# Attention with mixture of experts: attention outputs transposed into their own accumulator bank instead of the score ring

**Trace summary.** One profiled execution on the slowest core, in us unless ns is written; L12 is line 12 of the kernel. 1 busy time (PEld: TensorE's weight loads), 2 busy tenths in 40 slices (PEclk: granted clock), 3 DMA queues, 4 the chain that ended last, 5 costly groups with the idle time before them and its releaser, 6 DMA issues.

```text
span 974.2 us, 24194 instructions
## 1 busy us (share of the span) xinstructions
PE 886.2 (91%) x9354; PEld 453.7 (47%) x9355; DVE 818.1 (84%) x1609; ACT 659.1 (68%) x988; POOL 327.7 (34%) x346
## 2 busy tenths in 40 slices
PE   3879699979989999999999999998999999999996
PEld 2664333333424343433424333348999993434343
DVE  7989989988999999999999999996665658999333
ACT  6740057767777777778777777775555558888984
POOL 4760000100000344433367750003444443666300
PEclk9785579999999999999999999999999999999999
DMA  8699610843035440404123040321222218301011
GB/s 201 216 291 326 108 17 4 254 7 60 6 59 172 86 91 29 92 29 82 51 36 55 12 63 5 60 18 59 62 65 65 65 53 204 84 3 47 4 45 44
DMA packets 73379, 78.62 MB, mean 81 GB/s; under 512 B 19825, under 2 KB 52646, under 8 KB 73046
## 3 DMA queue, kind: packets, MB, share of 16 engines
q1 hardware_dynamic: 64472, 59.41, 27.1%
q0 software_dynamic: 8464, 17.58, 6.1%
q10 hardware_dynamic: 346, 0.28, 0.1%
HBM read 44.60 MB, written 32.65 MB: 79 GB/s over the span
## 4 chain that ended last, share of the span: by engine, by line
PE 56%; DVE 35%; issue 5%; DMA 2%; ACT 2%; SPq 0%; POOL 0%; DVEq 0%; ACTq 0%
DVE half_max L1096 26%; PE ps L1413 20%; PE ps L1345 13%; PE ps L1506 7%; PE ps L1515 6%; DVE xn L940 2%; PE ps L1354 2%; PE ps L1392 2%; PE ps L1367 2%; ACT work L849 1%; DVE half_max L1106 1%; DVE stats L926 1%; PE ps L1320 1%; DMA max_dram<-max_parts 1%; PE ps L1499 1%
## 5 line engine op out<-in xcount | busy, mean ns | idle before, releaser
L1096 DVE TENSOR_REDUCE half_max<-ps 128x1 f32<-128x512 f32 x948 | 592.0, 683 | 39.3 <-PE ps L1354 21.3
L849 ACT ACTIVATE work<-ps 128x1024 f32<-128x1024 f32 x512 | 495.9, 1021 | 151.6 <-PE ps L1376 88.9
L1345 PE MATMUL ps<-kf,qf 60*128 60x512 bf16 (+4 forms) x1392 | 258.1, 313 | 33.4 <-DVE half_max L1096 21.3
L1413 PE MATMUL ps<-work,vg 128*32 128x512 f32 x2048 | 274.6, 608 | 0.8 <-ACT work L849 0.8
L1345 PEld LDWEIGHTS ps<-kf,qf 60*128 60x128 bf16 x1392 | 71.0, 93 | 297.3 <-DVE half_max L1096 270.0
L1367 PE MATMUL ps<-qf,kf 63*128 63x512 bf16 (+4 forms) x1536 | 175.1, 307 | 5.2 <-DMA qf<-max_dram 3.3
L691 POOL TENSOR_TENSOR attn<-out_cols,recip 128x128 f32<-128x128 f32 x31 | 12.9, 417 | 395.8 <-DVE recip L1124 395.7
L900 ACT ACTIVATE work<-ps,bias_cols 128x128 f32<-128x128 f32 x284 | 81.2, 368 | 64.2 <-PE ps L1506 64.2
L720 POOL DMA_INDIRECT token_y<-slot_out,slot_homes x71 | 68.3, 962 | 98.9 <-DVE slot_out L1230 96.2
L1376 PE MATMUL ps<-ahead_sb,diag 64*128 64x64 f16 x1536 | 80.5, 190 | 0.0
L1506 PE MATMUL ps<-work 128*128 128x128 f32 x568 | 76.5, 278 | 1.7 <-DVE work L1215 1.7
(11 more groups left out here) (158 smaller groups left out, 712.8 us busy)
## 6 DMA issues: line engine op xcount, KB each, us to landing
qf<-q_dram SPq DMA_DIRECT2D x64, 192.0 KB
kf<-k_dram SPq DMA_DIRECT2D x32, 192.0 KB
slot_x<-picked POOLq DMA_DIRECT2D x1, 4608.0 KB, 18.3
slot_in<-slot_x SPq DMA_DIRECT2D x71, 64.0 KB, 1.7
xn<-in_L_attn_x SPq DMA_DIRECT2D x8, 512.0 KB, 5.0
vg<-v_dram SPq DMA_DIRECT2D x16, 236.0 KB, 7.4
v_dram<-work POOLq DMA_DIRECT2D x3, 944.0 KB, 8.6
w_sb<-in_L_ffn_w SPq DMA_DIRECT2D x1, 2048.0 KB, 9.5
```

The costliest lines, as they stand in the source:

```text
L849: nc.scalar.activation(probs[:, at % SLOTS, 2 * pair:2 * pair + 2, :].rearrange("p h q -> p (h q)"), ps[:, 2 * pair:2 * pair + 2, :].rearr ...
L1096: reduce(half_max[:, hg % 2, qt * GH + h, half:half + 1], ps[:, bank, :], AX.X, ALU.max).then_inc(s_free, 1)
L1345: m = mm(bank[:, a - first:z - first], qf[rows, hg, pair, BEFORE if past else AFTER, qt * P:(qt + 1) * P], kf[rows, hg, pair, a:z], start= ...
L1413: i = mm(ps[32 * h:32 * h + 32, O_BANK, :], vg[:, hg, col:col + 32], probs[:, at % SLOTS, h, :], start=kt == 0, stop=kt == KT - 1)
```

**Starting point.**

| what | before |
|---|---|
| time, median of 3 runs (lowest to highest) | 977.57 us (977.43 to 978.45) |
| the profiled execution: its own time, and its span | 976.06 us, 974.2 us |
| mean granted TensorE clock, share of full speed | 0.957 |
| busy, share of the span: TensorE matmul | 886.2 us, 91% |
| VectorE | 818.1 us, 84% |
| ScalarE | 659.1 us, 68% |
| GpSimd | 327.7 us, 34% |
| chain of work that ended last, by engine | TensorE 56%, VectorE 35%, issue 5%, DMA 2%, ScalarE 2% |

**Reference program.**

```python
xn = _layernorm(x)
qkv = (xn @ Wqkv + bqkv).reshape(B, L, 3, 16, 8)
scores = einsum('bqhd,bkhd->bhqk', q, k) / sqrt(8) + slopes * -abs(pos_q - pos_k)
probs = softmax(scores, axis=-1)
s = einsum('bhqk,bkhd->bqhd', probs, v).reshape(B, L, D) @ Wout + bout
# the other branch, on the same xn: layer norm, top-2 routing, gelu experts
g = silu(sum over the two experts of w_e * (gelu(xn2 @ w1_e + b1_e) @ w2_e + b2_e) + xn)
out = x + s * g
```

**Patch.** The transposes of a finished half now go into bank 4 itself instead of a bank of the score ring, with two semaphores of their own: `o_turned` (transposes done) and `o_taken` (ScalarE has copied them out). ScalarE takes them between the two exponentials of the step rather than behind both. In that step (kt = 0) TensorE's order is now scores, transposes, scores, values, where it was scores, values, transposes, scores; the values wait for `o_taken`. The ring has two fills less for each group of heads. The last half of all, at the end of the kernel, still goes through the ring.

```diff
--- before.py
+++ after.py
@@ -298,6 +298,7 @@
         s_ps, s_free, e_free = sem("s_ps"), sem("s_free"), sem("e_free")
         max_ready, max_step, parts_ready = sem("max_ready"), sem("max_step"), sem("parts_ready")
         o_free, recip_ready = sem("o_free"), sem("recip_ready")
+        o_turned, o_taken = sem("o_turned"), sem("o_taken")
         attn_ready = sem("attn_ready")
         slot_in_done = [sem(f"slot_in_done{i}") for i in range(4)]
         slot_turned, slot_t_ready = sem("slot_turned"), sem("slot_t_ready")
@@ -330,7 +331,7 @@
         ROUTE_FILLS = 2
 
         FILLS_0 = 2 * AHEAD_UNITS + 1 + 4
-        BATCH_FILLS = HG * (2 * UNITS + 1 + 2)
+        BATCH_FILLS = HG * (2 * UNITS + 1)
         MOE_AT = B - 1
         MAXIMA_AT = 9
 
@@ -408,13 +409,11 @@
                 return [("output", B - 1, 1), ("turn", B - 1, 1), ("multiply", B - 1, 1)]
             return [PROJECT_AT[step]] if last and step in PROJECT_AT else []
 
-        def fills_of(n, first, last, routing):
+        def fills_of(n, last, routing):
 
             at = n % STEPS
             pair = pair_at(at, last)
             fills = [("score0", "D"), ("score1", "D")] if pair else []
-            if output_at(at, first):
-                fills.append(("output", "A"))
             if ranks_at(at, routing) is not None:
                 fills.append(("rank", "D"))
             if pair:
@@ -427,7 +426,7 @@
 
             at, reads = {}, [before]
             for n in ns:
-                for name, reader in fills_of(n, n == 0, last, routing):
+                for name, reader in fills_of(n, last, routing):
                     at[n, name] = start + len(reads) - 1
                     d, a = reads[-1]
                     reads.append((d + (reader == "D"), a + (reader == "A")))
@@ -832,19 +831,19 @@
                 nc.scalar.activation(neg_max[:], ps[0:GH * KT, bank, 0:P], ACT.Identity, scale=-1.0)
                 nc.scalar.activation(max_parts[:, 0, :], ps[0:GH * KT, bank, 0:P], ACT.Identity, scale=-1.0).then_inc(e_free, 1)
 
-            def take_outputs(b, k, nth, half):
-
-                act.wait_ge(s_ps, b * BATCH_FILLS + k + 1)
+            def take_outputs(nth, half):
+
+                act.wait_ge(o_turned, nth + 1)
                 if not (isinstance(nth, int) and nth < 2):
                     act.wait_ge(attn_ready, nth - 1)
-                o = ps[:, score_bank(k), :].rearrange("p (t h c) -> p t h c", t=KT // 2, h=GH)
+                o = ps[:, O_BANK, :].rearrange("p (t h c) -> p t h c", t=KT // 2, h=GH)
                 nc.scalar.activation(out_cols[:, half * (KT // 2):(half + 1) * (KT // 2)], o[:, :, :, 0:VW],
-                                     ACT.Identity).then_inc(e_free, 1)
-
-            def exps(at, step):
+                                     ACT.Identity).then_inc(o_taken, 1)
+
+            def exps(at, step, pairs=range(2)):
 
                 act.wait_ge(p_free, step + 1)
-                for pair in range(2):
+                for pair in pairs:
                     act.wait_ge(st_ps, 2 * step + pair + 1)
                     nc.scalar.activation(probs[:, at % SLOTS, 2 * pair:2 * pair + 2, :].rearrange("p h q -> p (h q)"),
                                          ps[:, 2 * pair:2 * pair + 2, :].rearrange("p b q -> p (b q)"),
@@ -855,17 +854,19 @@
                 act.wait_ge(p_free, step + 1 + SLOTS)
                 nc.scalar.activation(o_sb[:, half * HALF:(half + 1) * HALF], ps[:, O_BANK, :], ACT.Identity).then_inc(o_free, 1)
 
-            def attention_step(b, n, plan, last=False):
+            def attention_step(b, n, plan, first=False, last=False):
 
                 at, step = n % STEPS, b * STEPS + n
                 hg, half = divmod(at // KT, 2)
                 owner = b + n // STEPS
-                if not (last and at == STEPS - 1):
+                if output_at(at, first):
+                    exps(at + 1, step + 1, (0,))
+                    take_outputs(2 * (owner * HG + hg) + half - 1, 1 - half)
+                    exps(at + 1, step + 1, (1,))
+                elif not (last and at == STEPS - 1):
                     exps(at + 1, step + 1)
                 if at % KT == KT - 1:
                     output_copy(half, step)
-                if (n, "output") in plan.at:
-                    take_outputs(b, plan.at[n, "output"], 2 * (owner * HG + hg) + half - 1, 1 - half)
                 if (n, "maxima") in plan.at:
                     spread_maxima(b, plan, plan.at[n, "maxima"], b * HG + hg + 1, score_bank(plan.at[n, "maxima"]))
                 gate = gate_at(at, last)
@@ -878,7 +879,7 @@
             nc.scalar.activation(bout_bc[:], bout_bc[:], ACT.Identity, scale=0.5)
             spread_maxima(0, routing_plan, 2 * FIRST_SPREAD, 0, wide_bank(2 * FIRST_SPREAD))
             exps(0, 0)
-            attention_step(0, 0, routing_plan)
+            attention_step(0, 0, routing_plan, first=True)
             for n in steps_of(False):
                 attention_step(0, n, routing_plan)
                 if n == ROUTE_EXP_AT:
@@ -1161,10 +1162,7 @@
                     score(0, 1)
                 if output_at(at - 1, first):
                     nth = 2 * (b * HG + (n - 1) // GSTEPS) + (n - 1) // KT % 2 - 1
-                    if (n - 1, "output") in plan.at:
-                        dve.wait_ge(e_free, act_read(b, plan, plan.at[n - 1, "output"]))
-                    else:
-                        dve.wait_ge(e_free, b * BATCH_READS[1] + plan.reads[plan.start][1])
+                    dve.wait_ge(o_taken, nth + 1)
                     sums_reciprocal(1 - half)
                 rank = ranks_at(at, routing)
                 if rank is not None:
@@ -1383,14 +1381,13 @@
                 pe.wait_ge(max_ready, group + 1)
                 turn(ps[0:GH * KT, bank, 0:P], row_max[:].rearrange("p h t -> p (h t)"), ident[:]).then_inc(s_ps, 1)
 
-            def turn_output(half, b, plan, k, nth):
+            def turn_output(half, nth, bank, done):
 
                 pe.wait_ge(o_free, nth + 2)
-                wait_bank(b, plan, k)
                 for j in range(4):
                     at = half * HALF + j * P
-                    i = turn(ps[:, score_bank(k), j * P:(j + 1) * P], o_sb[:, at:at + P], ident[:])
-                i.then_inc(s_ps, 1)
+                    i = turn(ps[:, bank, j * P:(j + 1) * P], o_sb[:, at:at + P], ident[:])
+                i.then_inc(done, 1)
 
             def rank(half, plan, k):
 
@@ -1405,8 +1402,8 @@
                 hg, half, kt = place(at)
                 if half == kt == 0:
                     pe.wait_ge(values_in[hg], 16 * (b + 1))
-                if kt == 0:
-                    pe.wait_ge(o_free, 2 * (b * HG + hg) + half + 1)
+                if kt == 0 and 2 * (b * HG + hg) + half:
+                    pe.wait_ge(o_taken, 2 * (b * HG + hg) + half)
                 pe.wait_ge(exp_done, 2 * step + 4)
                 for h in range(GH):
                     col = kt * VG + h * VW
@@ -1447,13 +1444,16 @@
                     score_pair_t(*nxt, 1, step + 1)
                 if pair:
                     score_pair(*pair, 0, b, plan, plan.at[n, "score0"])
-                weigh_values(owner, at, step)
                 if output_at(at, first):
-                    turn_output(1 - half, b, plan, plan.at[n, "output"], 2 * (owner * HG + hg) + half - 1)
+                    turn_output(1 - half, 2 * (owner * HG + hg) + half - 1, O_BANK, o_turned)
+                else:
+                    weigh_values(owner, at, step)
                 if ranks_at(at, routing) is not None:
                     rank(ranks_at(at, routing), plan, plan.at[n, "rank"])
                 if pair:
                     score_pair(*pair, 1, b, plan, plan.at[n, "score2"])
+                if output_at(at, first):
+                    weigh_values(owner, at, step)
                 if maxima_at(at, last):
                     k = plan.at[n, "maxima"]
                     wait_bank(b, plan, k)
@@ -1461,7 +1461,8 @@
                 for what, seq, c in project_at(at, last):
                     k = plan.at[n, (what, seq, c)]
                     if what == "output":
-                        turn_output(c, b, plan, k, 2 * (b * HG + hg) + c)
+                        wait_bank(b, plan, k)
+                        turn_output(c, 2 * (b * HG + hg) + c, score_bank(k), s_ps)
                     else:
                         project(what, seq, c, b, n, plan, k)
 
```

**Effect.** The kernel needs nearly the same time, 0.5% more.

| | before | after |
|---|---|---|
| median of 17 runs each (lowest to highest) | 977.43 us (974.41 to 982.09) | 983.63 us (978.90 to 987.01) |
| ratio to before, 95% interval | | 1.005 (1.0035 to 1.0064) |
| the profiled execution: its own time, and its span | 976.06 us, 974.2 us | 987.01 us, 985.2 us |

What follows compares the result with a forecast made beforehand. VectorE was taken to set the pace of the attention steps, with TensorE nearly as full. An average gain of 0.15 us over 31 steps made 4.6 us, giving 973 us, likely within 966 to 979 us.

Steps and rivals of the forecast that it cites:

- a gain of 0.15 us in each of 31 steps: First steps of halves: 0.2 us gained where the gap was 0.66 us, 0.1 where 0.33; together 4.6 us.
- VectorE's gap of 0.66 us closes: First step of a half: scores behind the transposes are there before VectorE runs dry at 400.42, closing its 0.66 us gap.
- A new gap of 0.35 us opens in the next step: Values move back, so the next pair reaches VectorE near 402.05, while its reductions end at 401.70: 0.35 us gap.
- The take between the exponentials costs nothing: ScalarE's second exponential ends near 401.0 instead of 400.3, just before TensorE needs its banks; no cost.
- The ring, freed of a fill, adds little: The score ring loses a fill that ScalarE held until 400.98; little gain, no size given.
- The strongest way to the other side: the take comes later than reckoned, 982 us: Values and transposed scores wait for ScalarE; VectorE's gap grows 0.15 us in 31 steps; slower by over 0.2%: chance 0.14.

**Why the kernel became slower where a gain was predicted.**

**The cause.** The forecast was 973 us, within 966 to 979 us, from a gain of 0.15 us in each of 31 steps; measured were 983.63 us, 0.5% over before. The change removes no work from TensorE, which in the first step of a half has four transposes to do on top and no time left. It only puts things in front of the values that TensorE, working in order, must wait for. That costs in two ways. In the last three of the 31 such steps, which have no score pairs, the values wait for ScalarE's take (its copy of the transposed outputs out of bank 4), 0.56 us in the trace, where TensorE had no wait before; these steps became 0.63, 0.67 and 0.77 us longer. With the steps behind them that is 2.3 us, the largest single part of the loss of 4.5 to 4.9 us (ratio 1.005, interval 1.0035 to 1.0064; a second comparison gave 1.0046, 1.0021 to 1.007). The kernel before with the new scheme in these three steps alone became 2.0 us longer there, and the changed kernel with the scheme of before in them 0.0 us. In most of the other 28 steps each costs 0.11 to 0.15 us (in three of sequence 1, steps 16, 40 and 48, nothing): in sequences 2 and 3 these make 0.25 to 0.37 us a sequence, with a gain at their start taken off, and in steps 8 to 39 of the last 0.65 us. Together 2.3 + 0.3 + 0.4 + 0.65 = 3.7 us. Steps 8 and 56 of sequence 1 add 0.3 us that both traces of after show, and in the first steps of sequence 4 with the experts both are about 0.4 us over the second trace of before. What is left of the loss can't be told from chance.

**"VectorE's gap of 0.66 us closes": right, in the 28 steps with score pairs.** No gap stood in front of the second pair of scores any more. The last three steps have no pairs, so there was no such gap to close, and the forecast had counted the gain there too.

**"A new gap of 0.35 us opens in the next step": right in kind, too small; this is the first step that failed.** It was 0.63 us, and 0.50 us where the old gap had been 0.33 us. A forecast gain of 0.2 us in such a step became a loss of 0.12 us (0.15 us where 0.1 us had been forecast). The values had been put at 1.05 us after the start of the transposes (399.0 to 400.05), and they came at 1.26 us (403.99 to 405.25). That sum left 0.45 us for the scores between them, and they took 0.67 us, where they had taken 0.27 us before: they met a ring of three banks that was still full, their second bank was in reduction, and TensorE waited for it. That is 0.40 us lost, against which the wait of the next pair for a bank and what hung on it gave back 0.28 us. With TensorE's order changed alone, and the transposes still in a ring bank, two steps took 6.40 us instead of 5.69 us and the kernel 998.3 us (1.0215 times before): the values behind a full ring are what costs in these steps, and bank 4 only softens it. The Trainium skill, page "PSUM — Partial Sum Buffer", section "Engine vs sequencer instructions", states that "MATMULs start and complete in program order"; the trace agrees, the values started only after the pair that stood at its bank for 0.20 us, though their own inputs and bank were free (the take ended at 404.97 us, the values began at 405.25 us).

**"The take between the exponentials costs nothing": right in the steps with score pairs, wrong in the last three; this is the second step that failed, and the dearer one.** With pairs the take was done 0.28 us before TensorE began the values. Without pairs nothing stands between transposes and values: the transposes are done after 0.66 us, the take can start only after 0.92 us of the first exponential and lasts 0.28 us, and TensorE waits for 0.56 us. The prediction had read one kind of step and multiplied by 31; a row of the last sequence would have shown that there TensorE goes from values to transposes to scores without a wait. That the values' dependence on the take is what costs, and not ScalarE's delayed second exponential, was shown by putting ScalarE's order back: both exponentials at once, then the take, made the kernel slower still, 989.8 us (1.0126 times before), with 4.26 us in the third of these steps instead of 3.33 us (2.56 us before).

**"The ring, freed of a fill, adds little": right.** One effect was not foreseen. At the start of sequences 2 and 3 the kernel before lost 0.70 us on a ring bank, in the step after the first, and after the change it does not. The kernel before, VectorE's reductions and TensorE's next scores, and then the scores after:

```profile
486.49 1.29 DVE L1096 TENSOR_REDUCE half_max<-ps 128x1 f32<-128x512 f32 x2 [0.65 <-PE ps L1354]
...
487.83 0.47 PE L1345 MATMUL ps<-kf,qf 60*128 60x512 bf16 x2 [0.70 <-DVE half_max L1096]
```

```profile
492.63 0.39 PE L1343 MATMUL ps<-kf,qf 60*128 60x512 bf16 x1
```

By the code of both kernels, the first three fills of the ring in a sequence wait until every earlier fill has been read. Before, VectorE ended the last of these reads at 487.78 us, after TensorE had come there. After, VectorE had run dry 0.63 us ahead of the new scores, so there was nothing left to wait for. The first eight steps of these sequences are 0.57 us shorter than before, twice. It is not the smaller number of fills, as the kernel with only TensorE's order changed keeps the old number and is as little longer there (0.03 us against 0.71 us in other stretches).

**"The strongest way to the other side: the take comes later than reckoned, 982 us": the way it went, in part.** This holds for the three last steps, with 0.6 to 0.8 us each instead of 0.15; in the others it was the ring.

**What to carry to other kernels.**

When work is moved on an engine that executes in order, list what the moved piece and everything behind it will wait for at the new place, not only where the gap of the bottleneck closes: here a gap of 0.66 us came back as one of 0.63 us a step later, because TensorE's work in the step was the same. A result turned back into its own accumulator bank spares a bank of a ring but ties the next accumulation to the copy out of it, and where nothing else stands between the two that is a bare wait, 0.56 us here. Multiply a step's gain only over steps of the same kind, and look at one step of each kind first.

**What the runs showed that was not expected.**

The wait for the maxima that go out to DRAM and come back, ahead of step 32 of the first sequence, took between 2.5 and 7.0 us in eight traces (3.6 and 2.5 before, 4.7 and 2.8 after, 6.0 with the take behind both exponentials, 4.2 with TensorE's order alone changed, 7.0 in the changed kernel with the old scheme in the last three steps, 4.5 in the kernel before with the new scheme there). The spread is as large as the whole effect of the change. Two traces can't be compared by their spans at this size; in sequences 2 and 3 and in the last 24 steps, two traces of one kernel agree to a tenth of a us.
